# Causal masks: full-array products replaced by quarter-array products with a half-swapped second mask

## What was changed

The identity of 128 rows and columns is replaced by its two blocks of 64 by 64 on the diagonal, in the upper left and the lower right quarter of the same 128 x 128 tile. A mask for one bank becomes two products of 64 rows, 64 columns and 512 elements. For the first bank the block of a half writes the same half of the partitions. For the second bank it writes the other half, and its moving operand is a second copy of the mask with the two halves of its partitions swapped. So the four products of two banks use the four quarters of the array. The swapped copies of both masks are made in slot 6 by four DMAs of 64 partitions on the queue of SyncE, and TensorE waits for them in slot 15.

```diff
     if routes:
+        swapped = sem("swapped")
...
     @block.sync
...
+            if routes and t == 6:
+                sp.wait_ge(t_done, 2)
+                for name in ("causal", "causal_t"):
+                    for half in range(2):
+                        to, rows = (slice(64 * k, 64 * k + 64) for k in (half, 1 - half))
+                        sp.dma_start(sb[name + "_swapped"][to, :, :], sb[name][rows, :, :]).then_inc(swapped, 16)
...
         def causal_mask(b, u, target, which, freed):
             if "causal" in stage(b):
                 after(pe, freed, 2 * b + u)
-                for j in range(2):
-                    nc.tensor.matmul(target[:, j, :], sb["identb"][:], stage(b)[which][:].rearrange("p h k -> p (h k)"),
-                                     start=True, stop=False, skip_group_check=True)
+                for half in range(2):
+                    rows = slice(64 * half, 64 * half + 64)
+                    for j in range(2):
+                        mask = stage(b)[which if j == 0 else which + "_swapped"]
+                        to = slice(64 * (half ^ j), 64 * (half ^ j) + 64)
+                        nc.tensor.matmul(target[to, j, :], sb["identb"][rows, rows],
+                                         mask[rows, :, :].rearrange("p h k -> p (h k)"),
+                                         start=True, stop=False, skip_group_check=True)
...
+            if routes and t == N - B - 1:
+                pe.wait_ge(swapped, 64)
...
+                                ("causal_swapped", [S, 4, S], BF16), ("causal_t_swapped", [S, 4, S], BF16),
...
+                      causal_swapped=sb["causal_swapped"], causal_t_swapped=sb["causal_t_swapped"],
```

## What the kernel has to compute

```python
def _L0_xattn_ref(query, key, value, yarn_positions, wq, wk, wv, wo_w, wo_b):
    ...
    Q = Q * cos + _rotate_half(Q) * sin
    K = K * cos + _rotate_half(K) * sin
    scores = jnp.einsum('bhqd,bhkd->bhqk', Q, K) * scale
    causal = jnp.triu(jnp.ones((Tq, Tk), dtype=bool), 1)
    scores = jnp.where(causal[None, None], -jnp.inf, scores)
    attn = jax.nn.softmax(scores, axis=-1)
    out = jnp.einsum('bhqk,bhkd->bhqd', attn, V)
    out = out.transpose(0, 2, 1, 3).reshape(B, Tq, D)
    return out @ wo_w.T + wo_b
...
x = _layernorm(x + _L0_xattn_ref(x, ctx_1024, ctx_1024, pos_S2, ...), axis=-1)
```

## The kernel as it stood

| what | value |
|---|---|
| time, median of 3 runs | 684.56 us (682.87 to 686.5) |
| the profiled execution: its own time, its span | 683.71 us, 681.7 us |
| TensorE matmuls busy | 573.7 us (84% of the span) |
| VectorE, ScalarE, GpSimd busy | 509.6, 386.1, 294.5 us |
| 140 to 170 us, inside the causal blocks: TensorE, VectorE, ScalarE, GpSimd busy | 29.33, 22.82, 18.96, 15.99 us of 30 |
| mean granted TensorE clock | 0.952 over the span, 1.00 from 60 to 230 us |
| mask products (L399) | 64 for the scores from 114.6 to 216.1 us, 64 for the second scores from 121.2 to 225.9 us |

### One profiled run, no edit

The page is one execution under the profiler, slowest core; times in us unless marked ns, Lnnn a source line. Parts: engine busy times, 40 slices in busy tenths (PEclk is TensorE's granted clock), DMA queues, the critical chain, the costliest instruction groups (busy, mean ns, idle before and its releaser), DMA issues. The chain is left out here.

```text
span 681.7 us, 18974 instructions
## 1 busy us (share of the span) xinstructions
PE 573.7 (84%) x7349; PEld 459.5 (67%) x7376; DVE 509.6 (75%) x1206; ACT 386.1 (57%) x817; POOL 294.5 (43%) x501
## 2 busy tenths in 40 slices
PE   1588899999998879878999999999998689998750
PEld 1356677777766666657888877888786467777640
DVE  5468888777877787876888888677766878888327
ACT  1468866556655411337656676666675457766423
POOL 1224566555542321123444555555466435532305
PEclk9879999999999898989999999999999889999965
DMA  4355655322320000000000000000001132230002
GB/s 141 90 165 157 190 133 131 73 56 49 73 63 3 1 1 1 1 0 1 2 1 1 2 1 1 2 1 1 1 2 48 48 87 64 49 87 3 1 0 62
DMA packets 41224, 30.63 MB, mean 45 GB/s; under 512 B 2736, under 2 KB 39344, under 8 KB 40496
## 3 DMA queue, kind: packets, MB, share of 16 engines
q1 hardware_dynamic: 40704, 29.13, 16.3%
q10 hardware_dynamic: 432, 0.29, 0.2%
HBM read 9.49 MB, written 1.05 MB: 15 GB/s over the span
## 5 line engine op out<-in xcount | busy, mean ns | idle before, releaser
L771 DVE TENSOR_REDUCE mx<-banks 128x8 f32<-128x1024 f32 x96 | 117.2, 1221 | 49.2 <-PE banks L410 48.8
L1834 POOL TENSOR_TENSOR P<-P,rinv 128x1024 f32<-128x1024 f32 x32 | 60.9, 1902 | 70.4 <-DVE rinv L1715 70.4
L1458 PE MATMUL banks<-xT,loaded_last 128*128 128x128 f32 x512 | 66.4, 278 | 1.9 <-ACT VW L1138 0.8
L637 ACT ACTIVATE PT<-banks 128x1024 f32<-128x1024 f32 x48 | 49.3, 1028 | 25.4 <-PE banks L428 25.1
L1458 PEld LDWEIGHTS banks<-xT,loaded_last 128*128 128x128 f32 x512 | 60.7, 192 | 4.3 <-issue 2.0
L637 ACT ACTIVATE P<-banks 128x1024 f32<-128x1024 f32 x48 | 49.5, 1031 | 23.7 <-PE banks L428 23.6
L900 POOL TENSOR_TENSOR ve<-mv,eps 128x1 f32<-128x1 f32 x48 | 9.2, 192 | 122.1 <-DVE mv L826 122.1
L1606 ACT ACTIVATE QW<-banks,d_qbs,d_qs 128x128 f32<-128x128 f32 x128 | 48.1, 460 | 15.5 <-PE banks L1458 15.5
L428 PE MATMUL banks<-big,minus 64*128 64x128 bf16 x768 | 54.9, 220 | 0.0
L1598 ACT ACTIVATE PT<-banks 128x1024 f32<-128x1024 f32 x32 | 32.8, 1025 | 34.8 <-PE banks L1439 34.7
L1711 DVE TENSOR_REDUCE rsum<-P 128x8 f32<-128x1024 f32 x32 | 39.0, 1218 | 17.1 <-ACT P L1593 17.0
(11 more groups left out here) (326 smaller groups left out, 1611.3 us busy)
## 6 DMA issues: line engine op xcount, KB each, us to landing
KW<-big SPq DMA_DIRECT2D x102, 128.0 KB, 2.6
VW<-big SPq DMA_DIRECT2D x42, 128.0 KB, 2.6
loaded_last<-in_last_dram SPq DMA_DIRECT2D x2, 768.0 KB, 4.8
loaded_late<-in_late_dram SPq DMA_DIRECT2D x1, 1026.0 KB, 5.9
loaded_late<-in_late_dram SPq DMA_DIRECT2D x1, 1025.5 KB, 5.9
ctx<-in_ctxT_dram SPq DMA_DIRECT2D x1, 1024.0 KB, 5.1
QW<-in_repeat_dram SPq DMA_DIRECT2D x1, 1024.0 KB, 6.6
kmask<-in_mask_BxS_ik_dram SPq DMA_DIRECT2D x1, 1024.0 KB, 5.3
```

The source lines that it names most:

```text
L637: nc.scalar.activation(probs[b % 2][:, u, :, :].rearrange("p h q -> p (h q)"), T_ps.rearrange("p a c -> p (a c)"), ACT.Exp).then_inc(exp_r ...
L771: nc.vector.tensor_reduce(sb["mx16"][:, :, 4 * g:4 * g + 4], S_ps.rearrange("p j (e k) -> p j e k", k=S), op=ALU.max, axis=AX.X).then_inc( ...
L1458: last = nc.tensor.matmul(bank[:, e * S:(e + 1) * S], weight[:, pair * 128:(pair + 1) * 128], sb["xT"][:, q, :], start=True, stop=True)
L1834: nc.gpsimd.tensor_tensor(sb["P"][:, u, :, :], sb["P"][:, u, :, :], bc(sb["rinv"][:, u, :], 2, S), ALU.mult).then_inc(p_ready, 1)
```

## Forecast, written ahead of the run

TensorE's instruction stream was taken to set the pace in the causal blocks. Middle masks 4 us plus end masks 1 to 2 us gave 5 to 6 us, some returning as waits: 679.8 us, range 676 to 685.5.

## Measured

Change in run time: -0.49%.

| | before | after |
|---|---|---|
| time, median of 16 runs each | 683.72 us (681.67 to 686.5) | 680.47 us (677.7 to 683.73) |
| ratio | | 0.9951, 95% interval 0.9934 to 0.9968 |
| profiled execution, its span | 681.7 us | 676.5 us |
| TensorE, VectorE, ScalarE, GpSimd busy | 573.7, 509.6, 386.1, 294.5 us | 569.7, 508.8, 385.4, 293.7 us |
| granted clock in the causal blocks (114 to 215 us) | 1.00 | 1.00 |

A forecast was written before the change was run, and what follows sets the result against it.

The forecast's parts named there:

- likeliest case: Whole kernel: faster by over 0.5%, chance 0.57, against 0.31 for within 0.5% and 0.12 for slower.
- Main cause: TensorE's mask products: four quarters side by side make two masks one 512-column pass, 0.21 us; a group saves 0.43.
- The rival: Two row halves cannot write one PSUM bank together: two passes, nothing saved, 688 us; slower had chance 0.12.
- The price of a change of array shape: TensorE's stream: 0.1 us charged per added change, one in the middle group and two at the end.
- the middle masks: Masks before the second half of the scores: 0.33 us saved in most slots, some 0.26 over 16 slots, 4 us.
- The busy share from 140 to 170 us: TensorE busy for 29.33 of 30 us there, so its instruction stream was taken to set the pace.
- The end masks: Masks before the transpose of the maxima: 0.2 us saved in six to eight slots where TensorE was late, 1 to 2 us.
- The copies: Swapped mask copies, made early, 64 KB each: should cost nothing.
- the allowance for waits: Some of the 5 to 6 us saved was expected to return as waits for VectorE and ScalarE.

## Review

### Why the prediction was right in its cause, and which terms were mis-sized

The prediction was 679.8 us with a range of 676 to 685.5 and faster by over 0.5% as the likeliest case. The medians give 680.47 us, 3.25 us less than 683.72, with a ratio of 0.9951 (0.9934 to 0.9968): inside the range and on the side that was forecast. At 0.49% it is just short of the likeliest case and falls into the second, within 0.5%, which had a chance of 0.31.

- **Main cause, right.** The kernel got faster because a pair of masks takes about half as long in TensorE's stream. A mask for two PSUM banks was two products of 512 columns, 0.43 us. Four quarter products are one pass: four start within 0.01 us and the next four follow 0.24 us later. With the same small products on only two quarters, each used twice, the step is 0.46 us and the kernel takes 686.99 us against 683.93 before (ratio 1.0049, 1.0025 to 1.0073). The gain comes from the four quarters at once, not from the smaller shape.
- **The rival, out.** Two row halves might not have been able to write one PSUM bank together, which was priced at 688 us. Here the upper left and the lower right quarter, which take different row halves, write the two partition halves of one bank, and they start within 0.01 us and cost one pass. The Trainium skill, "TensorEngine Tiling (Array Packing)", section "Gotcha 1: PSUM Pressure", says that different row tiles cannot access the same bank simultaneously; for quarters that write different partitions the measurement decides against the sentence.
- **The price of a change of array shape, right.** It was put at 0.1 us; the trace has 0.09 us between the last projection and the first mask. The Trainium skill, "TensorEngine Tiling (Array Packing)", section "Key Properties", says that a change of tiling mode drains TensorE, and the trace agrees, with this gap.
- **The step that was mis-sized: the middle masks.** They were to save some 0.26 us in each of 16 slots, 4 us. With quarter products in the middle group alone, slots 17 to 25 gained 2.48 us and slots 26 to 31 nothing (38.48 and 38.50 us). In nearly each slot up to 24 the saving is 0.3 us, as foreseen. In the last six slots VectorE also compares and selects tokens for the next layer, and comes to the maxima of the scores that the middle masks open only 0.9 us after these are ready. The busy share from 140 to 170 us was carried over to slots that have another limit.
- **The end masks: the sum right, its parts wrong.** They were to give 1 to 2 us, 0.2 in each of six to eight slots in which X is transposed ahead of the masks and nothing in the others, where the transpose of the maxima was taken to wait for VectorE already. With quarter products at the end alone the gain was 1.31 us in slots 17 to 25 and 0.59 us in slots 26 to 31, 1.90 us. But only four of the causal slots transpose X there, and these gained 0.2 us each; the other eleven gained 0.1 us each, because a wait was misread: it is a wait of the weight load of the transpose, and the product itself was held longer. In a late slot of the kernel before the split ended at 194.65 us, the weight load started at 194.70, and the transpose only at 194.81, when the last mask had streamed. The masks were hiding 0.11 us behind a wait that looked complete. That the two errors cancel is luck.
- **The copies, not quite free.** They were to cost nothing. The slot in which TensorE waits for the last load of constants took 6.11 us in both profiles of the kernel before, and 6.28 to 6.84 in one profile each of the five kernels with masks and copies; there this load landed in 3.5 to 4.1 us in place of 3.3. Why a load that is issued some 40 us after the copies lands later is open. In the time, the copies alone with full masks gave no difference that its scatter would show (ratio 0.998, 0.9956 to 1.0005).

The sum by slots is 3.82 and 0.62 us gained and 0.56 us lost, 3.88 us, against 5 to 6 forecast and 4.8 after the allowance for waits; the medians give 3.25. The middle masks fell 1.5 us short of their 4 us and the copies cost 0.56 us in the profile, while the end masks came out near the top of their range. The 680.47 us lie closer to 679.8 than the saving does to its forecast, also by luck: the forecast started from 684.56 us, the median of three runs, and the kernel before measured 683.72 over sixteen.

### What to carry to other kernels

A product with an identity that only brings a constant into PSUM can be cut into quarters that run at once, if the two banks of a pair are made to use different quarters; here a copy of the constant with its halves swapped does that, and the time of a pair of products fell from 0.43 to 0.24 us, at a price of about 0.1 us for each change of array shape. Before such a saving is multiplied by the number of slots, look at each kind of slot for the engine that ends the wait behind it. And a wait of a weight load for its data does not prove that the product behind it waits for that data: compare the end of the producer with the start of the product.

### What the hardware showed beyond this

- In the one run with all masks left out, TensorE's granted clock was at 1.2 GHz from 182 to 188 and from 202 to 208 us (mean 0.66 of 2.4 GHz in the two stretches of 10 us around these), after stretches in which TensorE had been busy for 7.57 and 7.80 of 10 us, and two slots took 8.10 and 8.00 us in place of 6.52 and 6.10. With the change the clock stayed at 1.00 in the causal blocks. So a kernel with less work for TensorE, in slots where another engine sets the pace, had two slots that were longer; that the missing work brought the clock down is read from this order and was not tested by a run of its own.
- The two profiles of the kernel before had spans of 681.7 and 680.0 us although slots 16 to 31 agreed to 0.02 us in sum: the scatter of the whole hides what the slots show to hundredths.
